# Early key maxima with fillers, more row tiles on ScalarE, and row groups and query weights split later in the head loop

## The chip, the cores and the metric

The kernel runs on the eight cores of one Trainium2 chip, two dies of four cores. Each core does one of the eight batch items; no core waits for another. The metric is the device time in microseconds of the slowest core; the spans of the eight cores are measured from each one's first to its last instruction. Engines are PE (TensorE), DVE (VectorE), ACT (ScalarE), POOL (GpSimd) and SP, which here only issues transfers.

## The reference

Per core: x is (256, 128), ctx is (1601, 128), cond is (128). Cross attention with 16 heads of 64 over the context rows and the latents themselves, then a mixture of 16 experts (top 2) and a shared unit.

```python
x = ctx layer norm with weights;  lat = layer norm(x), scaled by (1 + cond), shifted by cond
q = lat @ Wq.T                      # 256 queries, 16 heads
k, v = concat(x_ctx, lat) @ Wkv.T   # 1601 + 256 = 1857 keys
w = softmax(q k.T / 8);  x = x + (w @ v) @ Wo.T
y = layernorm(x);  top-2 of 16 experts with sigmoid gates
x = x + moe(y) + shared(y)
```

## The kernel before

Keys and values are never formed: the query side is folded, so that for each of 8 head pairs a matrix g (query times key weights) meets the normalised rows directly, and the softmax weights p are summed over the rows. Rows come in KT = 15 tiles of up to 128: 2 of latents (tiles 0, 1) and 13 of context (tiles 2 to 14, the last with 65 rows). For accuracy each operand is split into a high part, rounded to fp32r, and a low remainder, and each product is three matmuls (L1034 to L1036). As a rule ACT writes the high part and POOL subtracts to get the low one.

*Early stage.* Rows land, are normalised (DVE statistics; then POOL L461, ACT L616 and DVE L759, some tiles each), turned into columns by PE (`turn_rows`, L1077; first 8 tiles, later 7 more), copied out of PSUM by ACT as high part (L624) and as full values (L628), and POOL subtracts (L475). The first pair's score maxima come in 16 steps: PE writes a block of scores into one of three banks (`maxima`, L1129 to L1131), DVE reduces it (L813). Between them PE does the value products (L1047, weights `wv` by `wo`) and the value weights (`value_weights`, L1058), which ACT copies out (`value_weights_out`, L549). After the sixteenth, DVE takes the maximum, PE turns it (`shift`, L1140), DVE writes the shift into g (L824), and the first scores start (L1034).

*Head loop.* For n = 0 to 119 (pair p = n // 15, step k = n % 15) PE issues scores three tiles ahead, the side work of `slot_uses`, and then `values(n)`. Scores of tile n wait for the exponentials of tile n - 3, since there are three score banks. ACT does `exps(n)` (L581 full, L582 high part), POOL the low part (L500). Rows must be split too: groups of tiles in `GROUPS`, high part by ACT (`rows_high`), low by POOL (L482, L483). Query weights `wq_raw` are split into `wq_hi` and `wq_lo` (L504); `wq_split` counts the parts of the latter.

*Transfers of the expert weights.* They reuse space of the first inputs, so SP waits, in the order written:

```python
sp.wait_ge(value_copied, VALUE_PARTS)
sp.wait_ge(wq_split, 2)
sp.dma_start(late_raw[:, :, :], a["units"][:, READY:UNITS, :]).then_inc(late_in, 16)
sp.wait_ge(cols_split, COL_CHUNKS)
sp.wait_ge(rows_split, len(GROUPS))
for u in range(0, READY, BATCH):
    if u:
        sp.wait_ge(units_split, u)
    sp.dma_start(first_raw[:, :, :], a["units"][:, u:u + BATCH, :]).then_inc(weights_in, 16)
```

`late_raw` lies over wo, wv and `wq_raw`; `first_raw` lies over the rows. ACT's `split_high` (L591) splits one unit at each place of `SPLIT_AT`, the first at pair 1, step 3, right behind `exps(21)`; the first waits for `weights_in`. POOL follows with L509.

Of the kernel before, what the change touches and what calls it, by code (L numbers as in the profile page):

```python
# [25 lines left out]
P = 128  # L26
# [130 lines left out]
def build(nc, a, out):  # L157
    ctx = ExitStack()
    with ctx:
# [210 lines left out]
        def value_bank(j):  # L370

            if j == 1:
                return score[:, SBANKS - 1, :]
            return (o_ps[:, 1, :], score[:, 1, :])[j % 2 if j < 2 * VALUE_PARTS else 0]
# [34 lines left out]
        def _(pool):  # L409
# [67 lines left out]
            nc.gpsimd.tensor_tensor(wq_lo[:, P:2 * P], wq_raw[:, P:2 * P], wq_hi[:, P:2 * P].bitcast(F32), ALU.subtract).then_inc(wq_split, 1)  # L477
            for g, (lo, hi) in enumerate(GROUPS):
# [4 lines left out]
                nc.gpsimd.tensor_tensor(rows_lo[:, lo:hi, :], rows_in[:, lo:hi, :], rows_hi[:, lo:hi, :].bitcast(F32),  # L483
                                        ALU.subtract).then_inc(rows_split, 1)


# [40 lines left out]
        def _(act):  # L527
# [91 lines left out]


# [24 lines left out]
            first_weighed_high()  # L645
            act.wait_ge(rstd_done, 2)
            normalise(0)
            for j in range(2):
                cols_high_copy(j)
            for j in range(2):  # L650
                value_weights_out(j)
            act.wait_ge(rstd_done, 3)
            normalise(1)
            for j in range(2):
                cols_copy(j)
            for j in range(2, COL_CHUNKS):
                cols_high_copy(j)
            for j in range(2, VALUE_PARTS):
                value_weights_out(j)
            for j in range(2, COL_CHUNKS):  # L660
                cols_copy(j)
            act.wait_ge(wq_in, 16)
            nc.scalar.activation(wq_hi[:, P:2 * P], wq_raw[:, P:2 * P], ACT.Copy).then_inc(others_wq_high, 1)
            for g in range(len(GROUPS)):
                rows_high(g)
                value_weights_out(VALUE_PARTS + g)
            for n in range(LEAD):
                exps(n)

            for p in range(PAIRS):  # L670
                at = slot_uses(p)
                for k in range(KT):
# [3 lines left out]
                    if (p, k) in SPLIT_AT:  # L676
                        split_high(SPLIT_AT.index((p, k)))
                    if k == 0 and p >= 1:
# [57 lines left out]
        def _(dve):  # L736
# [147 lines left out]
            fold(t2, lat_w[:], lat_b[:], t2_done)  # L884
# [7 lines left out]
            for p in range(PAIRS):  # L892
                at = slot_uses(p)
                for k in range(KT + 1):
                    for u in at[k]:
# [6 lines left out]
                        elif u[0] == "q":  # L902
                            queries_high(u[1])
# [13 lines left out]
                    if p == 0 and k == 1:  # L917
                        dve.wait_ge(wq_in, 16)
                        nc.vector.tensor_copy(wq_hi[:, 2 * P:], wq_raw[:, 2 * P:]).then_inc(others_wq_high, 1)
# [92 lines left out]
        def _(pe):  # L1012
# [67 lines left out]
            def queries(p):  # L1080
# [6 lines left out]
                if p in (1, 2):  # L1087
                    pe.wait_ge(wq_split, p)
# [30 lines left out]
            def maxima(p, j):  # L1119
# [7 lines left out]
                def emit(m):  # L1127
                    if c == 0:
# [135 lines left out]
            for _, _, j in FIRST_MAX:  # L1264
                if j == TURN_LATE_AT:
# [3 lines left out]
                    pe.wait_ge(value_copied, 2)  # L1269
# [5 lines left out]
                maxima(0, j)  # L1275
# [9 lines left out]
            pe.wait_ge(value_copied, 2 * VALUE_PARTS)  # L1285
# [137 lines left out]
```

## Time and profile before

| | |
|---|---|
| runs | 300.57, 301.86, 301.87 us (median 301.86) |
| profiled execution | 299.88 us; span of its slowest core 298.1 us |
| spans of the eight cores | 295.4 to 298.1 us |
| busy, slowest core | PE 279.9 us, DVE 194.0, ACT 189.1, POOL 209.7 |
| first score of the head loop, core 0 | 28.85 us |

The times of the runs are those of the slowest core with what lies around its span. Busy time says which engine is used most, not which one a stage waits for; that is read from the idle time before an instruction, which the rows show in brackets with what ended it. Cores start within about 1 us of each other in their phases, so one core's timeline is used for order and durations.

### The profile page before, as it was taken

Reading aid. Unit: us, or ns where it says so; the run is one execution under the profiler, and the core shown is the slowest. Engines: PE = TensorE matmul, PEld = TensorE weight load, DVE = VectorE, ACT = ScalarE, POOL = GpSimd, SP = SyncE. Lnnn points to the kernel's source line nnn. Section 1 sums busy time; section 2 is a strip of 40 time slices with the busy share of each in tenths; the row PEclk is TensorE's granted clock in tenths of the full one; section 3 lists DMA queues with packets and bytes.
Section 4 is the critical chain, followed back from the end, with each engine's and each line's share of the span. In section 5 each row is a group of like instructions: output and inputs, shape, how many; then the busy total and the mean of one; then the engine's idle time right before and its main releaser. Section 6 shows DMA issues by size and latency. Waiting matters only on the chain. (4 is left out here: it accounts for less than half of the span.)

```text
span 298.1 us, 4449 instructions; the slowest of 8 cores (295.4 to 298.1 us)
## 1 busy us (share of the span) xinstructions
PE 279.9 (94%) x1460; PEld 228.9 (77%) x1460; DVE 194.0 (65%) x428; ACT 189.1 (63%) x377; POOL 209.7 (70%) x225
## 2 busy tenths in 40 slices
PE   7879889989999998999999999999999999888995
PEld 5547666758888886788888888888888788667994
DVE  5765966785668657875686677667666413557662
ACT  2638755558567855785677668656866797634552
POOL 5986858537788655978776877777888979513564
PEclk9977999999999999999999999999999999999999
DMA  7700008000000000300000000000000000000000
GB/s 174 238 3 0 1 16 328 1 0 0 2 0 0 2 1 1 132 2 1 0 2 0 0 2 1 0 3 0 0 2 0 0 1 3 0 0 0 3 2 18
DMA packets 2405, 7.02 MB, mean 24 GB/s; under 512 B 397, under 2 KB 974, under 8 KB 2254
## 3 DMA queue, kind: packets, MB, share of 16 engines
q1 hardware_dynamic: 2238, 6.60, 7.0%
q8 instruction: 12, 0.20, 0.3%
q10 hardware_dynamic: 144, 0.13, 0.2%
q14 instruction: 11, 0.09, 0.1%
HBM read 6.60 MB, written 0.13 MB: 23 GB/s over the span
## 5 line engine op out<-in xcount | busy, mean ns | idle before, releaser
L500 POOL TENSOR_TENSOR p_lo<-p,p_hi 128x512 fp32r<-128x512 f32 (+1 forms) x116 | 150.0, 1298 | 53.9 <-ACT p_hi L582 44.8
L581 ACT ACTIVATE p<-score 128x512 f32<-128x512 f32 (+1 forms) x120 | 72.3, 603 | 70.3 <-PE score L1036 67.2
L813 DVE TENSOR_REDUCE part_max<-misc 128x1 f32<-128x418 f32 (+1 forms) x128 | 76.7, 638 | 33.8 <-PE misc L1131 23.1
L582 ACT ACTIVATE p_hi<-score 128x512 fp32r<-128x512 f32 (+1 forms) x120 | 71.7, 598 | 0.0
L1034 PE MATMUL o_ps<-p_hi,keys_split 128*128 128x512 f32 (+1 forms) x120 | 48.7, 406 | 1.9 <-POOL p_lo L500 1.1
L1034 PE MATMUL score<-g_hi,keys_split 128*128 128x512 f32 (+1 forms) x120 | 47.8, 399 | 1.1 <-DVE g_hi L824 1.0
L1036 PE MATMUL o_ps<-p_lo,keys_split 128*128 128x512 f32 (+1 forms) x120 | 47.4, 395 | 0.0
L1036 PE MATMUL score<-g_lo,keys_split 128*128 128x512 f32 (+1 forms) x120 | 47.3, 394 | 0.0
L1035 PE MATMUL o_ps<-p_hi,keys_split 128*128 128x512 f32 (+1 forms) x120 | 47.3, 394 | 0.0
L1035 PE MATMUL score<-g_hi,keys_split 128*128 128x512 f32 (+1 forms) x120 | 47.1, 393 | 0.0
L1131 PE MATMUL misc<-keys_split,g_hi 128*128 128x418 f32 (+1 forms) x96 | 34.2, 419 | 1.2 <-DVE projections L773 1.0
L1034 PEld LDWEIGHTS score<-g_hi,keys_split 128*128 128x128 f32 (+1 forms) x120 | 22.1, 184 | 7.1 <-issue 1.9
L1036 PEld LDWEIGHTS score<-g_lo,keys_split 128*128 128x128 f32 (+1 forms) x120 | 22.1, 184 | 6.1
L1035 PEld LDWEIGHTS score<-g_hi,keys_split 128*128 128x128 f32 (+1 forms) x120 | 22.1, 184 | 5.7
L1034 PEld LDWEIGHTS o_ps<-p_hi,keys_split 128*128 128x128 f32 (+1 forms) x120 | 22.6, 188 | 5.1 <-POOL p_lo L500 1.7
L1036 PEld LDWEIGHTS o_ps<-p_lo,keys_split 128*128 128x128 f32 (+1 forms) x120 | 22.5, 188 | 5.2
L1035 PEld LDWEIGHTS o_ps<-p_hi,keys_split 128*128 128x128 f32 (+1 forms) x120 | 22.7, 189 | 2.8 <-issue 0.2
L1131 PEld LDWEIGHTS misc<-keys_split,g_hi 128*128 128x128 f32 x96 | 18.6, 195 | 6.5 <-issue 1.8
L523 POOL TENSOR_TENSOR p_lo<-p,p_hi 128x256 fp32r<-128x256 f32 x18 | 13.0, 736 | 9.6 <-ACT p_hi L713 9.6
L773 DVE TENSOR_TENSOR g_lo<-misc,g_hi 128x512 fp32r<-128x512 f32 x16 | 10.3, 686 | 11.4 <-ACT g_hi L538 11.4
L840 DVE RECIPROCAL rden<-misc 128x2 f32<-128x2 f32 x16 | 2.7, 170 | 20.0 <-PE misc L1192 17.6
L781 DVE CAST q_hi<-misc 64x256 fp32r<-64x256 f32 x28 | 11.8, 422 | 3.5 <-PE misc L1036 3.2
(225 smaller groups left out, 479.2 us busy)
## 6 DMA issues: line engine op xcount, KB each, us to landing
early<-in_units SPq DMA_DIRECT2D x2, 960.0 KB, 7.6
early<-in_units SPq DMA_DIRECT2D x1, 1536.0 KB, 6.5
early<-in_ctx SPq DMA_DIRECT2D x2, 384.0 KB, 3.4
early<-in_wv SPq DMA_DIRECT2D x2, 256.0 KB, 6.3
early<-in_wo_t SPq DMA_DIRECT2D x2, 256.0 KB, 7.4
early<-in_wk_t SPq DMA_DIRECT2D x1, 448.0 KB, 9.3
early<-in_wq_t SPq DMA_DIRECT2D x1, 448.0 KB, 9.6
head<-in_head ACTq DMA_DIRECT2D x1, 130.5 KB, 3.0
```

What stands on the lines that cost most here:

```text
L500: nc.gpsimd.tensor_tensor(p_lo[0:k, n % RP, :], p32[0:k, n % R32, :], p_hi[0:k, n % RP, :].bitcast(F32), ALU.subtract).then_inc(lows_done, 1)
L523: nc.gpsimd.tensor_tensor(hidden_lo[:, u % RH, :], hidden[:, u % RH, :], hidden_hi[:, u % RH, :].bitcast(F32), ALU.subtract).then_inc(low_ ...
L581: nc.scalar.activation(p32[0:k, n % R32, :], score[0:k, n % SBANKS, :], ACT.Exp)
L582: nc.scalar.activation(p_hi[0:k, n % RP, :], score[0:k, n % SBANKS, :], ACT.Exp).then_inc(exps_done, 1)
L773: ins = nc.vector.tensor_tensor(dst, src, hi.bitcast(F32), ALU.subtract)
L781: ins = nc.vector.tensor_copy(q_hi[rows, SX * h:SX * h + SX], misc[HEAD[h], i, 0:SX])
L813: nc.vector.tensor_reduce(part_max[:, part, c:c + 1], misc[:, i, 0:width], AX.X, ALU.max).then_inc(emptied[i], 1)
L840: chain(nc.vector.reciprocal(rden[:], view[:, :, D]))
L1034: mm(dst, lo, x_hi, start=start, stop=False)
L1035: mm(dst, hi, x_hi, start=False, stop=False)
L1036: return mm(dst, hi, x_lo, start=False, stop=stop)
L1131: return mm(m[:, 0:hi - lo], lhs(0), cols_hi[:, lo:hi], start=True, stop=True)
```

## The change

- ACT normalises tiles 2, 3, 4 (before 2, 3) and 11 to 14 (before 13, 14); DVE keeps tile 5; POOL keeps 6, 7 and 8 to 10 (before 8 to 12). ACT's first tiles go ahead of its copy of the first g, and its full column copies 0, 1 ahead of its late tiles.
- PE writes a filler matmul ahead of maxima 1 to 4; the value products follow maxima 4 and 5 (before 7 and 8); the second `turn_rows` stands ahead of maximum 7 (before 6); value weights go between maxima 8 to 13, and the last block behind the shift.
- ACT copies that last block after three exponentials; it also does the fold `t2` (before on DVE) and `q_hi` of pair 2 (before on DVE).
- Query weights: pairs 1 and 2 are split early; pairs 3 to 7 have their high part on DVE at pair 1, step 1 (before pair 0, step 1) and their low part on POOL behind tile n = KT + 6 = 21 (before n = 3), and `wq_split` reaches 2 there. PE waits for that at pair 3's query. SP's program is the same.
- Row groups 1, 2, 3 get their low parts on POOL behind tiles n = 2, 5, 7 (before ahead of the loop); groups 2 and 3 get their high parts on ACT in pair 0 at steps 1 and 2.

```diff
-ACT_ROWS = [range(LATS, LATS + 2), range(KT - 2, KT)]
-DVE_ROWS = range(LATS + 2, LATS + 4)
-POOL_ROWS = [range(LATS + 4, LATS + FULL // 2), range(LATS + FULL // 2, KT - 2)]
+ACT_ROWS = [range(LATS, LATS + 3), range(KT - 4, KT)]
+DVE_ROWS = range(LATS + 3, LATS + 4)
+POOL_ROWS = [range(LATS + 4, LATS + FULL // 2), range(LATS + FULL // 2, KT - 4)]
...
-TURN_LATE_AT = 6
-OTHERS_WQ_LOW = 3
-VALUE_PRODUCTS_AFTER = {7: range(0, 2), 8: range(2, 4)}
-VALUE_HALVES_FROM = 9
+TURN_LATE_AT = 7
+OTHERS_WQ_LOW = KT + 6
+VALUE_PRODUCTS_AFTER = {4: range(0, 2), 5: range(2, 4)}
+VALUE_HALVES = range(8, 14)
+PADDED = range(1, 5)
+EARLY_WQ = 3
+ROWS_LOW = {1: 2, 2: 5, 3: 7}
+ROWS_HIGH = {2: 1, 3: 2}
...
+                for g in range(1, len(GROUPS)):
+                    if n == ROWS_LOW[g]:
+                        rows_low(g)
                 if n == OTHERS_WQ_LOW:
                     pool.wait_ge(others_wq_high, 2)
-                    nc.gpsimd.tensor_tensor(wq_lo[:, 2 * P:], wq_raw[:, 2 * P:], wq_hi[:, 2 * P:].bitcast(F32), ALU.subtract).then_inc(wq_split, 1)
+                    nc.gpsimd.tensor_tensor(wq_lo[:, EARLY_WQ * P:], wq_raw[:, EARLY_WQ * P:], wq_hi[:, EARLY_WQ * P:].bitcast(F32),
+                                            ALU.subtract).then_inc(wq_split, 1)
...
+                elif u == ("q", 2):
+                    take(u, lambda m: [(q_hi[rows, SX * h:SX * h + SX], m[HEAD[h], 0:SX]) for h in range(2) for rows in HEAD], q_hi_done)
...
-                    if p == 0 and k == 1:
+                    if p == 1 and k == 1:
...
+                    if padded:
+                        mm(m[:], filler[:, 0:P], filler[:], start=True, stop=True)
...
-                if j >= VALUE_HALVES_FROM:
-                    value_weights(VALUE_PARTS + (j - VALUE_HALVES_FROM) // 2, (j - VALUE_HALVES_FROM) % 2)
-            value_weights(2 * VALUE_PARTS - 1, 1)
+                if j in VALUE_HALVES:
+                    value_weights(VALUE_PARTS + VALUE_HALVES.index(j) // 2, VALUE_HALVES.index(j) % 2)
             shift(0)
+            value_weights(2 * VALUE_PARTS - 1)
```

PE's order around the second turning, before: the matmuls named `misc<-keys_split,g_hi` are maxima, `score<-ident,early` the turning, `o_ps<-early` and `score<-early` value products.

```order
L1131 MATMUL misc<-keys_split,g_hi 128x512 x2
L1077 MATMUL score<-ident,early 128x128 x4
L1077 MATMUL o_ps<-ident,early 128x128 x2
L1077 MATMUL o_ps<-ident,early 128x65
L1131 MATMUL misc<-keys_split,g_hi 128x512 x2
L1047 MATMUL o_ps<-early 128x128
L1047 MATMUL score<-early 128x128
L1047 MATMUL o_ps<-early 128x128
L1047 MATMUL score<-early 128x128
L1131 MATMUL misc<-keys_split,g_hi 128x418
```

And in the changed kernel, from maximum 5 on:

```order
L1159 MATMUL misc<-keys_split,g_hi 128x512
L1073 MATMUL score<-early 128x128
L1073 MATMUL o_ps<-early 128x128
L1073 MATMUL score<-early 128x128
L1073 MATMUL o_ps<-early 128x128
L1159 MATMUL misc<-keys_split,g_hi 128x512
L1103 MATMUL score<-ident,early 128x128 x4
L1103 MATMUL o_ps<-ident,early 128x128 x2
L1103 MATMUL o_ps<-ident,early 128x65
L1159 MATMUL misc<-keys_split,g_hi 128x512
```

The value products (here their second half) have moved from behind the turning to ahead of it, and one more maximum stands ahead of it.

POOL's order from the end of the early stage into pair 1, before: `keys_split` of 640 and 256 columns are row groups, `p_lo` the tiles of the loop, `projections` of 768 columns the query weights, `first_split` an expert unit.

```order
L483 TENSOR_TENSOR keys_split<-early,keys_split 128x256 x2
L488 MEMSET m 128x16
L489 MEMSET early 128x16
L491 MEMSET m 1x16
L492 MEMSET early 1x16
L500 TENSOR_TENSOR p_lo<-p,p_hi 128x512 x4
L504 TENSOR_TENSOR projections<-early,projections 128x768
L500 TENSOR_TENSOR p_lo<-p,p_hi 128x512 x8
L500 TENSOR_TENSOR p_lo<-p,p_hi 65x512
L500 TENSOR_TENSOR p_lo<-p,p_hi 128x512 x9
L509 TENSOR_TENSOR first_split<-early,first_split 128x384
```

And in the changed kernel, from the first row group to the same unit:

```order
L507 TENSOR_TENSOR p_lo<-p,p_hi 128x512 x3
L490 TENSOR_TENSOR keys_split<-early,keys_split 128x640
L507 TENSOR_TENSOR p_lo<-p,p_hi 128x512 x3
L489 TENSOR_TENSOR keys_split<-early,keys_split 65x128
L490 TENSOR_TENSOR keys_split<-early,keys_split 128x256
L507 TENSOR_TENSOR p_lo<-p,p_hi 128x512 x2
L490 TENSOR_TENSOR keys_split<-early,keys_split 128x256
L507 TENSOR_TENSOR p_lo<-p,p_hi 128x512 x4
L507 TENSOR_TENSOR p_lo<-p,p_hi 65x512
L507 TENSOR_TENSOR p_lo<-p,p_hi 128x512 x9
L514 TENSOR_TENSOR projections<-early,projections 128x640
L520 TENSOR_TENSOR first_split<-early,first_split 128x384
```

Row groups stand between tiles of the first pair, and the query weights have moved from behind the fourth tile to behind the twenty-second, directly ahead of the first expert unit.

## Rows read from the trace of the kernel before

**Rows 1.** Spans and mean granted TensorE clock of the cores.

```profile
core 0: 296.0 us, clock 1.000
...
core 5: 298.1 us, clock 0.989
core 6: 296.2 us, clock 1.000
```

**Rows 2.** Windows of core 5, TensorE: window, length, busy, granted clock, DMA share, GB/s.

```profile
18.00:20.00 2.00, 1.86 (x11) 0.74 0.04 8
...
26.00:28.00 2.00, 2.00 (x11) 1.00 0.00 0
```

**Rows 3.** Timeline of core 0, early stage: start, length, instruction, count, idle before.

```profile
14.49 4.04 POOL L461 TENSOR_SCALAR early<-early,moments,rstd 128x127 f32<-128x127 f32 x5
...
15.44 0.88 ACT L616 ACTIVATE early<-early,shrunk,rstd 128x127 f32<-128x127 f32 x2
...
18.64 0.63 PE L1077 MATMUL score<-ident,early 128*128 128x128 f32 x4 [1.50 <-POOL early L461]
...
19.86 1.86 DVE L813 TENSOR_REDUCE part_max<-misc 128x1 f32<-128x512 f32 x3 [1.49 <-PE misc L1131]
...
23.39 2.46 DVE L813 TENSOR_REDUCE part_max<-misc 128x1 f32<-128x418 f32 x4 [0.63 <-PE misc L1131]
...
25.95 3.04 POOL L483 TENSOR_TENSOR keys_split<-early,keys_split 128x640 fp32r<-128x640 f32 x2
...
26.43 1.03 PE L1058 MATMUL score<-m_all,t 128*128 128x256 f32 x4
...
28.85 0.47 PE L1034 MATMUL score<-g_hi,keys_split 128*128 128x512 f32 x1 [0.97 <-DVE g_hi L824]
```

**Rows 4.** Timeline of core 0, first head pair.

```profile
39.31 1.82 POOL L504 TENSOR_TENSOR projections<-early,projections 128x768 fp32r<-128x768 f32 x1 [3.00 <-DVE projections L919]
...
40.49 0.36 PE L1101 MATMUL misc<-q_hi,projections 128*128 128x256 f32 x1 [0.65 <-issue]
...
42.42 0.50 PE L1034 MATMUL o_ps<-p_hi,keys_split 128*128 128x512 f32 x1 [0.75 <-POOL p_lo L500]
...
45.74 0.40 PE L1034 MATMUL o_ps<-p_hi,keys_split 128*128 128x512 f32 x1
...
56.69 1.72 DVE L781 CAST q_hi<-misc 64x256 fp32r<-64x256 f32 x4
...
61.55 0.40 PE L1140 MATMUL misc<-ident_r,neg_max 128*1 128x128 f32 x4 [1.00 <-DVE neg_max L818]
```

**Rows 5.** SP on core 0; then 960 KB transfers to landing: cores 0, 7, later alone.

```profile
41.65 79.13 SPq L402 DMA_DIRECT2D early<-in_units  x2
...
early<-in_units SPq DMA_DIRECT2D x1, 960.0 KB, 10.7
...
early<-in_units SPq DMA_DIRECT2D x1, 960.0 KB, 9.0
...
early<-in_units SPq DMA_DIRECT2D x1, 960.0 KB, 5.8
```

**Rows 6.** Timeline of core 0, second head pair.

```profile
74.49 0.40 PE L1034 MATMUL score<-g_hi,keys_split 128*128 128x512 f32 x1
...
75.38 0.60 ACT L581 ACTIVATE p<-score 128x512 f32<-128x512 f32 x1 [0.77 <-PE score L1036]
...
76.36 0.53 ACT L591 ACTIVATE first_split<-early 128x384 fp32r<-128x384 f32 x1
...
76.55 1.30 POOL L500 TENSOR_TENSOR p_lo<-p,p_hi 128x512 fp32r<-128x512 f32 x1 [0.58 <-ACT p_hi L582]
...
83.09 0.40 PE L1034 MATMUL score<-g_hi,keys_split 128*128 128x512 f32 x1
```

**Rows 7.** Fillers of core 5, at the start and near the end.

```profile
1.45 4.11 PE L1238 MATMUL o_ps<-filler 128*128 128x512 f32 x9 [1.45 <-DVE filler L851]
...
262.71 2.31 PE L1238 MATMUL o_ps<-filler 128*128 128x512 f32 x9
```

More of the change, by code:

```diff
@@ L370, in value_bank @@
         def value_bank(j):
-            if j == 1:
+            if j == 0:
                 return score[:, SBANKS - 1, :]
-            return (o_ps[:, 1, :], score[:, 1, :])[j % 2 if j < 2 * VALUE_PARTS else 0]
+            return (score[:, 1, :], o_ps[:, 1, :])[j % 2 if j < 2 * VALUE_PARTS else 1]
         block = ctx.enter_context(nc.Block())
@@ L476, in _, with rows_low @@
             pool.wait_ge(others_wq_high, 1)
-            nc.gpsimd.tensor_tensor(wq_lo[:, P:2 * P], wq_raw[:, P:2 * P], wq_hi[:, P:2 * P].bitcast(F32), ALU.subtract).then_inc(wq_split, 1)
-            for g, (lo, hi) in enumerate(GROUPS):
+            early_wq = slice(P, EARLY_WQ * P)
+            nc.gpsimd.tensor_tensor(wq_lo[:, early_wq], wq_raw[:, early_wq], wq_hi[:, early_wq].bitcast(F32), ALU.subtract).then_inc(wq_split, 1)
+            def rows_low(g):
+                lo, hi = GROUPS[g]
                 pool.wait_ge(high_set, g + 1)
@@ L484, in _ @@
                                         ALU.subtract).then_inc(rows_split, 1)
+            rows_low(0)
             pool.wait_ge(cols_split, COL_CHUNKS)
@@ L618, in normalise, with fold @@
                 ins.then_inc(act_rows, 1)
+            def fold(t, w, bias, signal):
+                chain(nc.scalar.activation(t[:], ident[:], ACT.Copy, scale=w))
+                chain(nc.scalar.activation(t[0:1, 1:P], minus_one[:].to_broadcast([1, D - 1]), ACT.Copy, scale=w[0:1, :]))
+                nc.scalar.activation(t[:, 0:1], bias, ACT.Copy).then_inc(signal, 1)
             def cols_high_copy(j):
@@ L644, in _ @@
             first_keys_out(1)
-            first_weighed_high()
             act.wait_ge(rstd_done, 2)
             normalise(0)
+            first_weighed_high()
             for j in range(2):
@@ L651, in _ @@
                 value_weights_out(j)
+            for j in range(2):
+                cols_copy(j)
             act.wait_ge(rstd_done, 3)
             normalise(1)
-            for j in range(2):
-                cols_copy(j)
+            value_weights_out(2)
             for j in range(2, COL_CHUNKS):
                 cols_high_copy(j)
-            for j in range(2, VALUE_PARTS):
-                value_weights_out(j)
+            value_weights_out(3)
             for j in range(2, COL_CHUNKS):
                 cols_copy(j)
+            value_weights_out(4)
             act.wait_ge(wq_in, 16)
[L663 to L666, printed above, removed]
+            nc.scalar.activation(wq_hi[:, P:EARLY_WQ * P], wq_raw[:, P:EARLY_WQ * P], ACT.Copy).then_inc(others_wq_high, 1)
+            rows_high(0)
+            value_weights_out(5)
+            fold(t2, lat_w[:], lat_b[:], t2_done)
+            value_weights_out(6)
+            rows_high(1)
             for n in range(LEAD):
                 exps(n)
+            value_weights_out(7)
             for p in range(PAIRS):
@@ L677, in _ @@
                         split_high(SPLIT_AT.index((p, k)))
+                    for g in (2, 3):
+                        if (p, k) == (0, ROWS_HIGH[g]):
+                            rows_high(g)
                     if k == 0 and p >= 1:
@@ L883, in _ @@
             latent_shift(0)
-            fold(t2, lat_w[:], lat_b[:], t2_done)
             def late_low(n):
@@ L902, in _ @@
                         elif u[0] == "q":
-                            queries_high(u[1])
+                            if u[1] != 2:
+                                queries_high(u[1])
                             if u[1] <= 2:
@@ L916, in _ @@
                         late_low(p * KT + k)
[L917 removed]
+                    if p == 1 and k == 1:
                         dve.wait_ge(wq_in, 16)
[L919 removed]
+                        nc.vector.tensor_copy(wq_hi[:, EARLY_WQ * P:], wq_raw[:, EARLY_WQ * P:]).then_inc(others_wq_high, 1)
                     if p == 0 and k == 11:
@@ L1086, in queries @@
                     pe.wait_ge(lat_done, 1)
-                if p in (1, 2):
-                    pe.wait_ge(wq_split, p)
+                if p in (1, EARLY_WQ):
+                    pe.wait_ge(wq_split, 1 if p == 1 else 2)
                 use(("q", p), lambda m: split_product(m[:, 0:SX], wq_hi[:, w], wq_lo[:, w], lat_hi[:], lat_lo[:]))
@@ L1117, in first_weigh, with maxima @@
                             ins.then_inc(filled[i], 1)
-            def maxima(p, j):
+            def maxima(p, j, padded=False):
                 if j == 0:
@@ L1268, in _ @@
                     pe.wait_ge(act_rows, 2)
-                    pe.wait_ge(value_copied, 2)
+                    pe.wait_ge(value_copied, 1)
                     turn_rows(2)
@@ L1274, in _ @@
                     pe.wait_ge(cols_high, j // 4 + 1)
-                maxima(0, j)
+                maxima(0, j, j in PADDED)
                 if j in VALUE_PRODUCTS_AFTER:
                     value_products(1, VALUE_PRODUCTS_AFTER[j])
-                if j >= VALUE_HALVES_FROM:
-                    value_weights(VALUE_PARTS + (j - VALUE_HALVES_FROM) // 2, (j - VALUE_HALVES_FROM) % 2)
-            value_weights(2 * VALUE_PARTS - 1, 1)
+                if j in VALUE_HALVES:
+                    value_weights(VALUE_PARTS + VALUE_HALVES.index(j) // 2, VALUE_HALVES.index(j) % 2)
             shift(0)
+            value_weights(2 * VALUE_PARTS - 1)
             pe.wait_ge(cols_copied, COL_CHUNKS)
-            pe.wait_ge(value_copied, 2 * VALUE_PARTS)
+            pe.wait_ge(value_copied, 2 * VALUE_PARTS - 1)
             for n in range(LEAD):
```

## The prediction

> **What bounds the kernel now.** I read the spans of the cores first, because the metric is the slowest: core 5 ends at 298.1 us, core 0 at 296.0 and core 6 at 296.2, and only the slow ones (4 and 5) have a granted clock below one [rows 1]. The windows show where: in core 5 the clock is granted at 0.74 in 18 to 20 us and is back at 1.00 in 26 to 28 [rows 2], that is, TensorE ran at 1.2 GHz for about 7 us, right behind the idle time in the early maxima. So about 1.9 us of the slowest core (298.1 - 296.2) is a clock drop that six cores do not have. I therefore make the sum for core 6 and take its order and durations from core 0, which is 0.2 us shorter.
>
> Next the timeline of the early stage [rows 3]: POOL normalises five late tiles from 14.49 to 18.53 us, PE turns them at 18.64 after 1.50 us idle, and DVE, which must do sixteen reductions, stands idle 1.49 us before the one at 19.86, and 0.63 us before the one at 23.39. First score: 28.85 us. Then the first pair [rows 4]: POOL's query weights (1.82 us, from 39.31, begun only when DVE had rounded them) push back the low part that PE waits for (0.75 us at 42.42); PE waits 0.65 us at 40.49, and 1.00 us for the second pair's maximum at 61.55. From there PE has work back to back.
>
> **The change, part by part.** *Early stage.* ACT now has four late tiles behind its two column copies. Before it began two at 15.44 us, 0.88 us the pair [rows 3], so about 0.4 us each after the first. Two copies (about 1.0 us, ACT's own pace before) and four tiles (0.88 + 2 x 0.4) end at about 18.1, PE turns at 18.2: only 0.4 us earlier, because ACT takes POOL's place as the last one. But the value products now stand ahead of the turning. So DVE does seven reductions without a pause, waits some 0.5 us for maximum 7 (before 1.49), and later each maximum with half a value block costs PE about 0.25 + 0.43 us (four matmul records of half blocks take 1.03 us [rows 3], PE's start distance is shorter) against DVE's 0.6, so little of the 0.63 us and its like stays. I count 1.9 us gained; the bounds are 0.4 (the turning alone) and 2.7 (all of DVE's idle time: 1.49 + 0.63, and smaller ones that sum to 0.6, an estimate from that view). The fillers cost nothing: they run while PE waits for DVE to free a bank. The last block behind the shift costs nothing either: 0.86 us (two halves of 0.43) lies inside the 0.97 us in which PE waits for DVE's shift [rows 3]; uncovered it would be 0.86.
>
> *First pair.* The query weights' 1.82 us leave POOL, the row groups come in: group 1 with 640 columns (two of those took 3.04 us [rows 3], so 1.5 each) behind tile 2, the others about 1.1 and 0.7 later. I followed POOL and ACT from the first score on: p_lo(3) ends 8.8 us behind it, PE wants it at about 9.0, so this is just hidden; if not, up to 1.5 us is lost. ACT has two row copies (0.5 and 0.4) and one block (0.5) more ahead of the second key copy; DVE's subtraction behind that ends at 11.3 instead of 11.5, so the step at 40.49 starts only 0.3 earlier. What is gone is the wait of 0.75 us behind POOL and what hung on it: ACT's exponentials and g. By my count the values of tile 5, which were at 45.74 (16.9 behind the first score), come at 14.6: 2.3 us. And the four casts of 1.72 us [rows 4] leave DVE for ACT, which needs about 1.2 in a pause: the maximum of 61.55 comes 0.6 earlier. Sum 2.9 us; bounds 0.6 (the last alone) and 4.3 (every wait of PE in this pair: 0.65, 0.75, 1.00 of [rows 4] and five smaller, an estimate).
>
> *Second pair: where the time is lost.* SP's program is unchanged, and it issues both transfers of expert weights only when `wq_split` is 2. That is now behind tile 21. Who waits: ACT at `split_high(0)`, straight behind `exps(21)`, for `weights_in`; behind it exps(22) and all later ones; behind these PE's scores(25), and POOL's unit split. Count from PE's start of scores(21), s = 74.49 in [rows 6]:
> - POOL's p_lo(21) starts at s + 2.06 (76.55) and takes 1.30: s + 3.36. Query weights of 640 columns: 1.5. SP issues the large transfer and then the one for `weights_in`, before at 41.65 [rows 5], 0.5 behind POOL's end (39.31 + 1.82 [rows 4]): s + 5.4.
> - It lands 10.7 us after its issue, with the large one ahead of it [rows 5]: s + 16.1.
> - ACT: 0.53 for the unit, 1.1 for the two exponentials of 22 (75.38 to 76.47 for 21 [rows 6]), 0.1 to PE: scores(25) at s + 17.8.
> - PE has work until 83.09, s + 8.6, where scores(25) starts now [rows 6].
>
> Stall: 17.8 - 8.6 = 9.2 us. In the cores the landing took 9.0 to 10.7 us [rows 5], so 7.5 to 9.2. Before, ACT came to this place at 76.36 [rows 6], 24 us behind the landing (41.65 + 10.7), so the same wait cost nothing.
>
> *What is late next.* POOL must do a unit (1.0 us) and a low part (1.30) before values(22), and again for the next tiles, against PE's 1.8 per tile: about 0.6 us (0 to 1.5). And the clock: in the early stage a pause of under 2 us was followed by half clock on two cores [rows 2]; a pause of 9 us will do it on all. At the kernel's start nine fillers take 4.11 us, 457 ns each, and late in it 2.31 us, 257 ns each [rows 7]. So I take 4.1 us at 1.2 GHz after the pause. PE does in it what it could in 2.05; of the loss of 2.05 some 0.75 lies inside the waits for POOL: 1.3 us. Bounds 0 and 3.5 (half of the 7 us of [rows 2]).
>
> That is also how the Trainium skill has it ("TensorE: Matmul & The Clock Gate", section "What's actually happening"): the throttled state is the default, and activity is what releases it. The trace agrees, with 457 ns against 257 ns for the same filler. Had the array kept its clock over a pause, the sum below would be 1.3 us less.
>
> *The sum* (core 6): 296.2 - 1.9 - 2.9 + 9.2 + 0.6 + 1.3 = 302.5 us of span. What lies around the span is 299.88 - 298.1 = 1.8, so a profiled execution would take 304.3, against 299.88 before. The median before is 301.86, 2.0 above its profiled execution, the fastest run 0.7 above. Part of that is probably the clock drop on more cores, which the change may remove, so I carry 1.4 over, the middle of the two: 305.7 us. All bounds at once would give 298.5 (296.2 - 2.7 - 4.3 + 7.5 + 1.8) and 312 in profiled time; neither corner is likely.
>
> **The rivals.**
> 1. *The transfer is hidden after all (the other side).* Without a stall the sum is 296.2 - 4.8 + 1.8 + 1.4 = 294.6 us. PE's cover ends 3.2 us after the issue, and of that 1.7 belong to ACT, so the landing would have to take 1.5 us. For it: 8.6 us of PE work is still ahead when ACT stops. Against it: even alone the 960 KB took 5.8 us [rows 5]. If the two transfers did not delay each other, the landing would be 5.8, the stall 4.3 and the time 300.8. Below a landing of about 6.3 us the change is not slower in the profiled sum (304.3 - 299.9 = 4.4 less than 10.7). I give 0.05 to hidden, 0.05 to 5.8.
> 2. *The stall, and the early stage gains nothing.* ACT's row copies, value blocks and fold all grow there; if it falls behind, or a core's clock still drops before the turning (PE has a pause of some 1 us there yet), the slowest core keeps 1.5 to 2.6 us more: about 308. For it: ACT becomes the last one at the turning. 0.15.
> 3. *The stall, but larger gains.* All idle time of DVE and PE in the first 34 us of loop and all early pauses vanish and the landing is at 9.0: 1 to 3 us less, 301 to 303, within 0.5% of before. 0.08.
>
> My forecast, stall with gains as summed: 0.67, from 303.4 to 307.5.
>
> **How the numbers follow.** 0.5% (1.5 us) is about what a measurement can tell from no change here. The forecast and rival 2 are slower: 0.82, with rare worse ones (a longer cold stretch) 0.83. Same: rival 3 and the 5.8 landing, 0.12. Faster: hidden, 0.05. The range leaves out hidden, most of rival 3 and what lies over 309: 302.8 to 309.0.
>
> **What would show it.** In the changed kernel SP's issue of the first units on core 0 stands near 75 us (74.5 - 4.8 + 5.4) instead of 41.65; ACT waits about 10 us behind its exponential of tile 21 before its first unit (L602 in the new file), and PE about 9 us for ACT before one of its scores, with a granted clock of 0.5 for some microseconds behind it. The first score comes near 27 us on core 0, and the clock stays at 1.00 in the early stage on all cores. I would be wrong if ACT finds the units landed, if PE's pause is under 5 us, or if the first pair does not shorten.

## The result, and the profile after

The changed kernel takes **322.84 us** (median of 4 runs, 322.38 to 323.10) against 301.33 us before (4 runs, 300.57 to 301.87): a ratio of 1.071, 95% interval 1.066 to 1.077. It is slower, as forecast, but by 21.5 us and not by 4; the time lies 14 us above the range. Ratios, here and below, leave out runs in which one die was slower as a whole. In each of the changed kernel's first six runs (322.07 to 323.35 us, the four of the median among them) four or six cores took 15 to 22 us longer than the others, always in the pairs 0-1, 2-3, 4-5, 6-7. The spans and mean granted TensorE clocks of all cores in its profiled execution (322.6 us) show that; [rows 1] are those of before:

```profile
core 0: 317.6 us, clock 0.895
core 1: 320.8 us, clock 0.891
core 2: 317.2 us, clock 0.894
core 3: 320.2 us, clock 0.890
core 4: 302.0 us, clock 0.983
core 5: 299.7 us, clock 0.981
core 6: 318.7 us, clock 0.893
core 7: 320.8 us, clock 0.890
```

Two cores came out near the sum (302.5 us of span): 302.0 and 299.7. The other six lost some 18 us more, and their clock says how. The profile page's line of granted clock in 40 slices (tenths of full speed, on the slowest core):

```profile
PEclk9999999999668888888888888888888899999999
```

TensorE's windows of core 1, a slow one (window, length, busy, granted clock, DMA share, GB/s):

```profile
90.00:92.00 2.00, 2.00 (x6) 0.50 0.00 0
92.00:94.00 2.00, 2.00 (x9) 0.77 0.00 0
94.00:96.00 2.00, 2.00 (x15) 0.89 0.00 0
96.00:98.00 2.00, 2.00 (x10) 0.81 0.00 0
100.00:200.00 100.00, 99.27 (x454) 0.81 0.03 11
254.00:256.00 2.00, 2.00 (x12) 0.99 0.00 0
```

and the same of core 4:

```profile
84.00:90.00 6.00, 2.85 (x7) 0.50 0.11 45
90.00:92.00 2.00, 2.00 (x7) 0.66 0.00 0
92.00:94.00 2.00, 2.00 (x12) 1.00 0.00 0
100.00:200.00 100.00, 98.80 (x513) 1.00 0.03 11
```

Both cores stand still, both come out of it at half clock (0.50, 1.2 GHz), and both are back at full clock for a moment. Core 4 stays there. Core 1 falls at 95 us to a third level, 0.81 of full speed, and holds it until 254 us: 159 us, in which TensorE is busy without a gap and gets 454 matmul records done per 100 us instead of 513. The single matmul tells the same. Core 0 at 0.81:

```profile
148.71 0.43 PE L1060 MATMUL o_ps<-p_hi,keys_split 128*128 128x512 f32 x1
...
150.02 0.43 PE L1062 MATMUL score<-g_lo,keys_split 128*128 128x512 f32 x1
```

Core 4 at 1.00:

```profile
149.11 0.40 PE L1060 MATMUL o_ps<-p_hi,keys_split 128*128 128x512 f32 x1
...
150.28 0.39 PE L1062 MATMUL score<-g_lo,keys_split 128*128 128x512 f32 x1
```

The last of these six matmuls starts 1.31 us behind the first at 0.81 and 1.17 us at full clock: 0.262 against 0.234 us each. Over 159 us that is 159 x (1 - 0.234/0.262) = 17 us, an estimate, beside 18.4 us between the mean span of the six slow cores (319.2) and that of the two others (300.9). So nearly the whole surprise is this level of the clock.

The pause itself is the one that was forecast. SP, ScalarE, TensorE and POOL of core 1 (timeline: start, length, instruction, count, idle before and what ended it):

```profile
74.59 0.33 SPq L400 DMA_DIRECT2D early<-in_units  x1
75.02 0.38 SPq L406 DMA_DIRECT2D early<-in_units  x1
...
85.16 0.52 ACT L602 ACTIVATE first_split<-early 128x384 fp32r<-128x384 f32 x1 [13.54 <-DMA early<-in_units]
...
86.72 0.80 PE L1060 MATMUL score<-g_hi,keys_split 128*128 128x512 f32 x1 [8.31 <-ACT p_hi L593]
87.31 0.63 PE L1061 MATMUL score<-g_hi,keys_split 128*128 128x512 f32 x1
...
85.77 0.99 POOL L520 TENSOR_TENSOR first_split<-early,first_split 128x384 fp32r<-128x384 f32 x1 [11.26 <-ACT first_split L602]
```

SP issues at 74.6 and 75.0 us (near 75 was forecast), ScalarE has to wait for the landing 10.1 us later, TensorE stands 8.31 us (6.8 to 8.8 over the cores, 7.5 to 9.2 forecast), and its second matmul behind that lasts 0.63 us, where one takes 0.39 at full clock.

The two gains are there as well. The early stage of core 0, which answers to [rows 3]:

```profile
18.01 0.60 PE L1103 MATMUL score<-ident,early 128*128 128x128 f32 x4
...
19.21 5.41 DVE L839 TENSOR_REDUCE part_max<-misc 128x1 f32<-128x512 f32 x9 [0.30 <-PE misc L1159]
...
24.88 0.40 PE L1168 MATMUL misc<-ident_r,neg_max 128*1 128x128 f32 x4 [1.20 <-DVE neg_max L844]
...
26.25 0.47 PE L1060 MATMUL score<-g_hi,keys_split 128*128 128x512 f32 x1
...
40.66 0.39 PE L1060 MATMUL o_ps<-p_hi,keys_split 128*128 128x512 f32 x1
...
56.08 0.41 PE L1168 MATMUL misc<-ident_r,neg_max 128*1 128x128 f32 x4 [0.70 <-DVE neg_max L844]
```

Nothing precedes the turning at 18.01 any more (it waited 1.50 us), DVE does nine reductions in a row, and the first score starts at 26.25 instead of 28.85. The last two rows answer to [rows 4]: tile 5's values at 40.66 instead of 45.74, and 0.70 us of wait for the last maximum instead of 1.00.

### The profile page after: what moved, and what is told of

The parts are those of the page before. It is cut to its first block and busy times, and to the rows that moved or that the text cites. A ratio compares the mean times of both kernels' runs of the same rounds, so it can differ in the third digit from the quotient of the medians.

```text
span 320.8 us, 4453 instructions; the slowest of 8 cores (299.7 to 320.8 us)
## 1 busy us (share of the span) xinstructions
PE 298.6 (93%) x1462; PEld 249.1 (78%) x1462; DVE 190.4 (59%) x420; ACT 192.6 (60%) x387; POOL 207.1 (65%) x223
## 5 line engine op out<-in xcount | busy, mean ns | idle before, releaser
L1060 PE MATMUL score<-g_hi,keys_split 128*128 128x512 f32 (+1 forms) x120 | 51.2, 427 | 8.5 <-ACT p_hi L593 8.3
L1060 PE MATMUL o_ps<-p_hi,keys_split 128*128 128x512 f32 (+1 forms) x120 | 52.1, 434 | 0.8 <-DVE p_lo L914 0.8
L1062 PE MATMUL score<-g_lo,keys_split 128*128 128x512 f32 (+1 forms) x120 | 50.7, 423 | 0.0
L1061 PE MATMUL score<-g_hi,keys_split 128*128 128x512 f32 (+1 forms) x120 | 50.7, 422 | 0.0
L1061 PE MATMUL o_ps<-p_hi,keys_split 128*128 128x512 f32 (+1 forms) x120 | 50.6, 422 | 0.0
L1062 PE MATMUL o_ps<-p_lo,keys_split 128*128 128x512 f32 (+1 forms) x120 | 50.5, 421 | 0.0
L1060 PEld LDWEIGHTS score<-g_hi,keys_split 128*128 128x128 f32 (+1 forms) x120 | 24.6, 205 | 15.5 <-ACT p_hi L593 8.8
L1062 PEld LDWEIGHTS o_ps<-p_lo,keys_split 128*128 128x128 f32 (+1 forms) x120 | 25.1, 210 | 5.4
L1062 PEld LDWEIGHTS score<-g_lo,keys_split 128*128 128x128 f32 (+1 forms) x120 | 24.6, 205 | 6.0
L1061 PEld LDWEIGHTS score<-g_hi,keys_split 128*128 128x128 f32 (+1 forms) x120 | 24.6, 205 | 5.7
L1060 PEld LDWEIGHTS o_ps<-p_hi,keys_split 128*128 128x128 f32 (+1 forms) x120 | 25.3, 211 | 3.9 <-DVE p_lo L914 1.2
L1061 PEld LDWEIGHTS o_ps<-p_hi,keys_split 128*128 128x128 f32 (+1 forms) x120 | 25.2, 210 | 2.7 <-issue 0.2
L1159 PEld LDWEIGHTS misc<-keys_split,g_hi 128*128 128x128 f32 x96 | 20.4, 213 | 6.0 <-DVE projections L799 1.2
L520 POOL TENSOR_TENSOR first_split<-early,first_split 128x384 fp32r<-128x384 f32 x10 | 10.0, 1005 | 11.3 <-ACT first_split L602 11.3
```

The lines of the kernel that those rows point to most:

```text
L1060: mm(dst, lo, x_hi, start=start, stop=False)
L1061: mm(dst, hi, x_hi, start=False, stop=False)
L1062: return mm(dst, hi, x_lo, start=False, stop=stop)
L1159: return mm(m[:, 0:hi - lo], lhs(0), cols_hi[:, lo:hi], start=True, stop=True)
```

## The experiments

The time of before that stands beside a run was taken with it on the same chip; the experiments went over three chips. "0.81" below means: a pair of cores with a mean clock near 0.89 and some 15 to 22 us more than the cores without it; the counts are of all runs of a kernel. A run without a trace has only the mean clock of each core, so there 0.81 is read from that mean. None of the 50 runs of the kernel before that stand beside the experiments had 0.81 (its lowest mean clock was 0.98).

**1. Is it the moved query weights?** The changed kernel with them where they were:

```diff
-OTHERS_WQ_LOW = KT + 6
+OTHERS_WQ_LOW = 3
-                    if p == 1 and k == 1:
+                    if p == 0 and k == 1:
                         dve.wait_ge(wq_in, 16)
```

> The changed kernel with the query weights of pairs 3 to 7 split at their old places (high part at pair 0, step 1, low part behind tile 3), all else kept. Theory P (TensorE's common pause of 8 us, and nothing else, brings the clock of 0.81 behind it): no pause, clock 1.00 in the loop on all cores, and the gains of the early stage and most of the first pair show: 294 to 298 us. Theory D (the denser early stage and loop start of the change draw the 0.81): still a granted clock near 0.89 on most cores, 310 us or more.

Measured: 295.06 us (294.70 to 295.31, 4 runs) against 301.65, ratio 0.981 (0.976 to 0.985); no core under 0.997. Without the pause the rest of the change is a gain of 6.6 us.

The other way round, the kernel before with nothing but the late query weights (same lines, and `EARLY_WQ = 3`):

> The kernel before with only the query weights of pairs 3 to 7 split late (high part at pair 1, step 1, low part behind tile 21), so that both transfers of expert weights wait for that. Theory P: TensorE pauses some 8 us on all cores near tile 25, and about 0.81 follows on most cores: 324 to 329 us. Theory D: a pause, half clock for some microseconds and then 1.00: 308 to 312 us.

Measured: 324.81 us (307.31 to 326.93, 4 runs); 0.81 in three of four runs, on one pair, one pair and two pairs. The run without is 307.31. So this one edit makes the pause, and with it 0.81 in most runs, in either kernel.

**2. Is it the order on SP?** The changed kernel, and SP issues the first units ahead of the late ones and of the wait for the query weights:

```diff
-            sp.wait_ge(value_copied, VALUE_PARTS)
-            sp.wait_ge(wq_split, 2)
-            sp.dma_start(late_raw[:, :, :], a["units"][:, READY:UNITS, :]).then_inc(late_in, 16)
             sp.wait_ge(cols_split, COL_CHUNKS)
             sp.wait_ge(rows_split, len(GROUPS))
+            sp.dma_start(first_raw[:, :, :], a["units"][:, 0:BATCH, :]).then_inc(weights_in, 16)
+            sp.wait_ge(value_copied, VALUE_PARTS)
+            sp.wait_ge(wq_split, 2)
+            sp.dma_start(late_raw[:, :, :], a["units"][:, READY:UNITS, :]).then_inc(late_in, 16)
```

> The changed kernel with SP issuing the first units' transfer ahead of the large late one, so that it waits for the row groups only and not for the query weights. Theory P: landed some 20 us before ScalarE needs it, no pause, clock 1.00, 293 to 297 us, a little faster than with the weights moved back, since the query weights stay out of the first pair. Theory D: 0.81 on most cores all the same, 310 us or more.

Measured: 294.07 us (median of 4 runs) against 301.65, ratio 0.976 (0.969 to 0.982). Three runs took 292.98 to 294.28 us. The fourth, which is not in the ratio, took 324.09 us, with all four cores of one die at a mean clock of 0.82 to 0.85: if 0.81 was the only lower level in it, it stood for some 80 to 95% of that run (an estimate from the means). That run has no trace, so why it came without the pause of the changed kernel is open. On core 0 the issues and the two marks of the stages are

```profile
41.98 0.33 SPq L400 DMA_DIRECT2D early<-in_units  x1
74.12 0.33 SPq L403 DMA_DIRECT2D early<-in_units  x1
...
26.36 0.47 PE L1059 MATMUL score<-g_hi,keys_split 128*128 128x512 f32 x1
...
56.24 0.40 PE L1167 MATMUL misc<-ident_r,neg_max 128*1 128x128 f32 x4 [0.68 <-DVE neg_max L843]
```

The late transfer still goes out at 74.12 us, but nobody waits for it there. In three of four runs this keeps all gains of the late query weights and none of the cost; the three later versions without a pause (experiment 8, 12 runs) had no run like the fourth.

**3. Pause or standstill of the array?** The changed kernel, and TensorE does 36 filler products where it would wait (they are read by nobody):

```diff
+                    if (p, k) == (1, 7):
+                        i, turn = TURNS.turn(("max", 2, 12))
+                        pe.wait_ge(emptied[i], turn)
+                        for _ in range(PAUSE_FILLERS):
+                            mm(misc[:, i, :], filler[:, 0:P], filler[:], start=True, stop=True)
```

> The changed kernel with 36 filler matmuls (about 7.8 us at 2.4 GHz) that TensorE does in the pause ahead of the scores of tile 25, in a bank that is free. The wait for the transfer is unchanged. Theory P in its form that the array going idle and starting again is what counts: granted clock stays 1.00 through the pause and behind it, 299 to 303 us. If instead the late transfer, or the length of the wait on the other engines, brings the 0.81, it comes here too: 318 us or more.

Measured: 303.38 us (median of 7 runs) against 301.65, ratio 1.007 (1.003 to 1.010). Six runs took 302.94 to 303.79 us; the seventh took 323.04, with one pair at 0.88 and the other pair of that die at 0.97. It has no trace, so whether the fillers covered the pause in it is not known. Core 1 of another run:

```profile
77.91 8.34 PE L1327 MATMUL misc<-filler 128*128 128x512 f32 x36
86.75 0.50 PE L1061 MATMUL score<-g_hi,keys_split 128*128 128x512 f32 x1 [0.50 <-ACT p_hi L594]
...
85.20 0.52 ACT L603 ACTIVATE first_split<-early 128x384 fp32r<-128x384 f32 x1 [13.91 <-DMA early<-in_units]
```

and its window:

```profile
80.00:90.00 10.00, 9.47 (x41) 1.00 0.39 136
```

ScalarE waits as long as ever (13.91 us), useful work is resumed at the same time (86.75), but the clock is 1.00 throughout, and in six of seven runs some 20 us are gone. The transfer and the stalled engines are all still there; only the array was kept busy.

**4. Does it need the transfer?** The kernel before, and ScalarE itself makes the pause, with 19 chained copies at the fourth tile of the second pair; no transfer moves:

```diff
+                    if (p, k) == (1, 3):
+                        act.wait_ge(filler_set, 1)
+                        for _ in range(BUSY_ACTS):
+                            chain(nc.scalar.activation(busy[:], filler[:].bitcast(F32), ACT.Copy))
```

> The kernel before, and ScalarE makes 19 chained copies of 128x512 elements at the fourth tile of the second pair (some 10 us of work that nothing reads), so that TensorE stands still for about 8 us there; the transfers stay where they were, and the computation is untouched. Theory R (restart: after a pause of several microseconds that all cores make at once, TensorE runs at half clock and then, on pairs of cores, at 0.81 for most of the loop, whatever made the pause): slowest core 0.81 in the windows behind the restart on at least one pair of cores in most runs, 318 to 330 us. Rival M (the moving data has a part in it: it comes only when a transfer of expert weights lands in the pause): half clock for some microseconds, then 1.00, 309 to 313 us, no core under a mean clock of 0.97.

Measured: 310.88 us (309.91 to 326.45, 4 runs) against 300.47; TensorE stands for 7.24 us, half clock follows, and 0.81 comes on one pair in one of four runs. Neither theory fits all four: 0.81 can come without a moved transfer, but most runs lacked it, and these took what Rival M had said (309 to 313).

**5. Does the length matter?** The changed kernel with `OTHERS_WQ_LOW = KT + 3` and `KT + 5`:

> The changed kernel with the query weights of POOL three tiles earlier (behind tile 18 instead of 21). A tile takes 1.8 us, so both transfers are issued 5.4 us earlier and TensorE's pause is 8.5 - 5.4 = 3.1 us. Theory R, if any pause of more than a microsecond or so is enough: half clock, then 0.81 on pairs of cores in most runs, 313 to 318 us. Rival L (the length of the pause decides): no 0.81 in the loop, and 294.5 (without the pause) + 3.1 + 0 to 2 for half clock, 297.5 to 300 us.

> The same with the query weights one tile earlier (behind tile 20): a pause of 8.5 - 1.8 = 6.7 us. Theory R: 0.81 on pairs of cores in most runs, 316 to 321 us. Rival L with its limit between 3.1 and 6.7 us says the same; with its limit above 6.7 us: no 0.81, 301 to 304 us.

Measured, three tiles: pauses of 2.8 to 4.9 us; 300.83 us (300.06 to 317.70, 12 runs); 0.81 in four of twelve runs, each time on one pair. The runs without it give a ratio of 0.999 (0.996 to 1.002). One tile: pauses of 4.6 to 6.9 us; 319.99 us (302.27 to 320.72, 6 runs), 0.81 in four of six. Core 1 of the first, which stood for 3.48 us before 81.48, was back at full clock within seven microseconds:

```profile
82.00:84.00 2.00, 2.00 (x6) 0.50 0.00 0
86.00:88.00 2.00, 2.00 (x8) 0.80 0.00 0
88.00:90.00 2.00, 2.00 (x12) 1.00 0.00 0
```

Half clock followed on every core that has a trace but core 3 of the first kernel, which stood for 2.82 us and kept 1.00. In these kernels 0.81 follows more often behind a longer pause: in 4 of 12 runs, 4 of 6, and 9 of 10 of the changed kernel (six first runs and the control below), which ran on other chips. But length is not all: the pauses of 7.24 us in experiment 4 and its repetition had it in one of ten. Rival L had no 0.81 at all behind the shortest pause, so as written it falls too.

**6. The pause on the best version, and a control.** The changed kernel again; then experiment 2's kernel with 20 copies on ScalarE as in experiment 4:

> The changed kernel itself, as a control on the chip of the next run: 0.81 on two to three of the four pairs of cores in every run, as in its first runs, 322 to 323.5 us.

> The changed kernel with the first units' transfer ahead of the late one (so no wait for a landing), and 20 chained copies of 128x512 elements on ScalarE at the fourth tile of the second pair: a pause of TensorE of about 8 us, some 9 us later in the program than in the changed kernel, with no large transfer in it. Theory R (the pause and the restart alone): 0.81 on two to three pairs in nearly every run, as in the control, 320 to 324 us. Rival M (how often depends on the transfers, or on how they spread the cores' restarts over 4 us): 0.81 on no pair or one, as in the scalar pause on the kernel before (one pair in four runs), most runs 294 + 8 + 2 = 304 us (302 to 306).

Measured: control 321.70 us (303.96 to 322.19, 4 runs), 0.81 in three of four runs, on one pair each. Scalar pause 321.05 us (303.39 to 321.55, 8 runs), 0.81 in seven of eight, mostly on one pair. (The expectation put the pause 9 us too late: it stands in the same place as the changed kernel's.) Core 6, a slow one:

```profile
71.10 13.22 ACT L703 ACTIVATE busy<-filler 128x512 f32<-128x512 f32 x20
```

and its windows of TensorE:

```profile
80.00:84.00 4.00, 0.00 (x0) 0.77 0.16 65
86.00:88.00 2.00, 2.00 (x5) 0.50 0.00 0
92.00:94.00 2.00, 2.00 (x14) 1.00 0.00 0
96.00:98.00 2.00, 2.00 (x9) 0.81 0.02 4
106.00:250.00 144.00, 143.27 (x648) 0.81 0.02 8
254.00:256.00 2.00, 2.00 (x10) 0.96 0.00 0
```

The 0.81 ends here where it did in the changed kernel, at 254 us. No engine waits for a transfer here, so the wait for a landing is not needed. But the DMA share shows that the late transfer of experiment 2, out at 74 us, still runs in the first part of this pause (0.16 in 80 to 84), which I had overlooked. The control's run without 0.81 is worth a look: 303.96 us, spans of 299.5 to 302.2 us, where the prediction's sum had 304.3 and 302.5.

**7. Transfer, chip or kernel?** The same pause with both transfers out of the way (experiment 1's kernel and the 20 copies), beside the last kernel as a control, the pause on the kernel before again, and the control with the 36 fillers of experiment 3:

> The changed kernel with POOL's query weights back at their early place (so both transfers of expert weights are done by 50 us) and the 20 chained copies on ScalarE at the fourth tile of the second pair: a pause of TensorE of about 8 us in the same place as in the changed kernel, and no transfer near it. Theory R (the pause is enough): 0.81 on at least one pair of cores as often as in the control beside it (in most runs), the slowest core 318 to 322 us there. Rival M (what is missing in the scalar pause on the kernel before is the transfer that reaches into the pause): 0.81 in at most one run in four, most runs 295 + 8 + 1.5 = 304 to 305 us.

> The control for this chip, the scalar pause with the late 1536 KB transfer (it is issued at 74 us and, as the trace shows, reaches 1 to 3 us into the pause): 0.81 in most runs as on the other chip (seven of eight), 320 to 322 us.

> The scalar pause on the kernel before, on this chip (one run in four had 0.81 on a pair): if chips differ in how often it comes, its share here goes with the control's (most runs, 325 to 327 us). If the transfer or the place makes it rare: at most one run in four, 310 to 312 us.

> The control's kernel with 36 filler products of TensorE in the pause (8.35 us of work that nothing reads; in the changed kernel they took its place). ScalarE's pause and the transfer stay. If the array's activity through the pause is what keeps its clock: no half clock, no 0.81 on any pair, all cores over 0.995 and 302 to 304 us. If 0.81 comes from something else that the pause does to the cores (their spread, the other engines' stop): 0.81 in most runs as in the control.

| kernel (same chip) | time, us | runs with 0.81 |
|---|---|---|
| pause, no transfer near it | 305.03 (304.63 to 323.62) | 2 of 6, both pairs of a die |
| control: pause, tail of the late transfer in it | 320.69 (304.31 to 321.64) | 4 of 6 |
| pause on the kernel before | 310.79 (310.16 to 311.96) | 0 of 6 |
| control with fillers in the pause | 302.26 (301.87 to 302.92) | 0 of 10 |

TensorE's windows of core 0, in the pause without transfer (DMA share 0.00):

```profile
78.00:86.00 8.00, 1.30 (x6) 0.73 0.00 0
90.00:92.00 2.00, 2.00 (x6) 0.53 0.00 0
```

and in the filled one:

```profile
78.00:86.00 8.00, 8.00 (x37) 1.00 0.18 77
90.00:92.00 2.00, 2.00 (x12) 1.00 0.00 0
```

The filled pause settles the main point: same kernel, same chip, same stall of ScalarE, same transfer; with the array busy no core of ten runs had half clock or 0.81 (mean clocks of 0.994 and more), with it standing still half clock came in every run and 0.81 in four of six. Were the fillers without effect, ten without and four of six with it would come about by chance in under 1% of cases. The pause without any transfer had 0.81 in two of six: a transfer is not needed. Whether it makes 0.81 likelier (4 of 6 against 2 of 6) these counts cannot say, nor why the pause on the kernel before had it in one of ten runs over two chips.

**8. Where the gains come from.** Experiment 2's kernel with one part undone each: `PADDED = range(0)`; the casts of the third pair's queries back on VectorE; `ACT_ROWS`, `DVE_ROWS` and `POOL_ROWS` as before.

> The best version so far (the changed kernel with the transfer of the first units ahead of the late one) without the four filler products in the early maxima. If the fillers keep the clock up through the early stage, one or more cores show a clock under 1.00 between 18 and 27 us and the slowest is 1 to 2 us later than in the version with them (294.1 us), 295 to 296.5 us. If the value products that now stand in the gaps do it alone: 293.5 to 294.5 us, no core under 0.995. If the fillers cost something: under 293.5 us.

> The first-units-first version (294.1 us) with the four casts of the third pair's queries back on VectorE. The prediction put the move at 0.6 us: 294.7 us, and TensorE's wait for the second pair's last maximum 1.2 to 1.3 us instead of 0.7. If ScalarE's 1.2 us there come on the path in exchange, 294.0 us or less.

> The first-units-first version with the late rows shared as before (ScalarE 2, VectorE 1 of the middle two more, POOL 5). If the early stage's gain of 2.5 us comes mostly from the value products that now fill VectorE's and TensorE's gaps, the first score stays within 0.7 us of 26.4 us and the time within 294 to 295 us. If it comes from the shares (POOL's five tiles made TensorE wait 1.5 us), the first score is at 27.5 us or later and the time 295 to 296.5 us.

| undone | time, us | ratio to before | what the rows show |
|---|---|---|---|
| nothing (exp. 2) | 294.07 | 0.976 (0.969 to 0.982) | first scores 26.1 to 27.8 |
| fillers | 292.92 (292.80 to 293.79) | 0.973 (0.968 to 0.979) | 26.2 to 27.7, clock 0.997 and more |
| casts | 294.07 (293.93 to 294.20) | 0.977 (0.973 to 0.981) | wait 1.04 to 1.08 us instead of 0.68 to 0.71 |
| row shares | 293.27 (293.05 to 294.06) | 0.975 (0.971 to 0.979) | first scores 26.4 to 27.6 |

```profile
56.95 0.41 PE L1164 MATMUL misc<-ident_r,neg_max 128*1 128x128 f32 x4 [1.08 <-DVE neg_max L841]
```

This is the wait with the casts on VectorE again. None of the three parts, undone by itself, costs anything that these runs can measure. What they leave of the early stage's change is mainly the order: the value products and halves among the maxima, which give VectorE a product to reduce and TensorE something to do while it waits. That is concluded from what is left over; no run undoes the order itself. In these versions every core keeps its clock there (means of 0.997 and more, one core in one run of experiment 2 at 0.994), whereas in the 50 runs of before one or more cores had a mean clock under 0.992 in every run, with the drop of [rows 2] where a profile shows it. In the medians 301.65 - 294.07 = 7.6 us, of which the two stages make 5.3 on core 0 (61.55 - 56.24); the other 2.3 us are what that clock can be worth on the slowest core at most, an estimate, as no run has the one without the other.

## Why the prediction was wrong

- **The stall, right in kind and somewhat long.** The late query weights hold back SP's transfers, and with them ScalarE, TensorE and POOL: shown by the rows above, and by experiments 1 and 2, where the wait is gone. SP issues the first units at 74.3 to 75.0 us (75.1 forecast for core 0, 74.4 there). The stalls are 6.8 to 8.8 us for 9.2 (7.5 to 9.2), mainly because the first units land 8.7 to 10.6 us behind their issue and not 10.7.
- **Early stage, right and a little better.** 28.85 - 26.25 = 2.6 us on core 0 for 1.9, inside the bounds of 0.4 and 2.7. The reason was half right: the shares of the rows do nothing that can be measured (experiment 8), which leaves the order of PE's work.
- **First pair, right in its sum.** From the first score to the second pair's last maximum it was 61.55 - 28.85 = 32.70 us, now 56.08 - 26.25 = 29.83: 2.87 us for 2.9. The values of tile 5 come 14.4 us behind the first score (40.66) for 14.6. The casts were overrated: 0.38 us of wait and nothing in the time, for 0.6. The query weights' removal alone is worth 2.6 us (experiment 1's second kernel: 58.52 - 28.40 = 30.12), the rest alone 1.6 (its first: 57.94 - 26.81 = 31.13); together they make 2.9, so they overlap.
- **The failed step: the clock behind the pause.** It stood in the sum as 1.3 us, with bounds of 0 and 3.5, from rows in which half clock was all that followed a pause. Half clock came on all eight cores, as said, and cost 2.2 us where it can be had by itself (the pause with and without fillers, one chip: 304.31 and 304.57 less 302.26). The 0.75 us that were to hide in waits for POOL did not: on the two cores at full clock TensorE has no wait for POOL behind the pause that the timeline shows, so the 0.6 us for POOL are not there either. But behind it a level that no row of before shows, 0.81 for 159 us, cost six cores some 18 us. With that term the sum would be 302.5 + 18 = 320.5 us of span, where 320.8 was measured; that it fits so closely is partly luck, as the stall and POOL were put too high, and half clock and the early gain too low. ("All bounds at once" come to 296.2 - 0.4 - 0.6 + 9.2 + 1.5 + 3.5 + 1.8 = 311.2, not 312, which changes nothing.) The error is in the bound of the clock's term: a state that the trace of before does not show was taken to be impossible, though the pause itself lay outside everything in that trace.
- **What a reader of the trace of before could have known.** There the array is dense and at full clock; core 0:

```profile
100.00:200.00 100.00, 98.80 (x508) 1.00 0.03 11
```

and the changed kernel's rows have 0.81 in the same stretch. The Trainium skill knows such a level ("TensorE: Matmul & The Clock Gate", section "Seeing it yourself"): a peak-current limiter that takes a whole die to 13/16 of its clock, 0.8125, once three of its cores run dense matmuls. The level agrees with the rows (0.81), the condition doesn't: by it the kernel before would have run at 0.81 with its eight dense cores, and in 50 runs it never did; behind a standstill it came in 34 of 62, and mostly on one pair of cores. The fourth run of experiment 2, whose kernel makes no pause there, had it on a whole die for most of the run and looks more like what that section has. Here the measurement decides.
- **The rivals.** Rival 1 fell (ScalarE did wait), rival 2 fell (the early stage gained), rival 3 had the gains of the early stage nearly at their bound but not the time. The kernel of the forecast exists: in the one control run without 0.81 the changed kernel took 303.96 us, inside the range.

## What to carry to other kernels

Before a wait is moved, list every queue that it gates: here moving 1.5 us of POOL work behind tile 21 dragged two transfers behind it, and a new order of SP's waits and transfers kept the gain and lost the stall (294 us in three of four runs). In a kernel whose eight cores are all dense, as here, price a standstill of TensorE not by its length alone: one of 8 us cost some 2 us of half clock, and pauses of 3 to 9 us cost some 17 us more in anything from none to all of the runs, by kernel. If a pause can't be avoided, fill it with products that nobody reads: 8.3 us of fillers turned 320.7 us into 302.3.

## What the runs showed of the hardware that was not expected

- A third level of TensorE's granted clock, 0.81, which came 2 to 6 us after full clock had returned behind a pause (core 0: full from 89 us, 0.81 from 95; core 1: 93 and 95), held for 159 us of dense work, and ended on all six cores at 254 to 256 us.
- It comes and goes on its cores together, not at a fixed distance from each one's pause: in the changed kernel's profile TensorE resumes at 84.6 to 87.0 us and full clock returns at 88.5 to 93, but all six cores fall at 94 to 95.5. The one other profile with it, the slow pair of experiment 6, on another kernel, has the same two times, 94.5 and 254 to 255, with TensorE busy without a gap at the end (2.00 us of 2.00). Whether the level lasts some 160 us each time, or ends with something that the other cores do, is open.
- It came in pairs of cores (0-1, 2-3, 4-5, 6-7) and, as far as the mean clocks tell, never on one core of a pair: one to three pairs a run.
- At 0.81 a matmul of 512 columns starts every 0.262 us instead of 0.234: 12% later, less than the 23% that the ratio of the clocks would give.
- Counts of runs with it: pauses with the array idle, 34 of 62 over seven kernels; pauses filled, 1 of 17; no pause, none of the 50 of before and none of 16 of four versions, and one of four of experiment 2's kernel, there on a whole die and by the means for most of the run. What decides whether it comes, in one kernel on one chip, stays open.
